# A vision tower on one core: announcing the closing branch of each engine's image loop

## The chip, the cores and the metric

The kernel runs on one core of a Trainium2 chip. The metric is the time of one execution in device microseconds. Three runs of the kernel before gave 5117.29, 5102.94 and 5099.24 us; their median is 5102.94 us.

## What is computed

64 images of 3 x 224 x 224 go through three stages, all in float32:

```python
# 1. tokens: each image and four copies shifted by 8 pixels, cut into 16x16 patches
patches = patches.transpose(0, 2, 4, 3, 5, 1).reshape(B, h * w, p * p * C5)   # 196 x 3840
h = (layernorm(patches) * ln_gamma + ln_beta) @ W.T + b                       # 196 x 192
# 2. attention, 12 heads of 64, on layernorm(h)
dots = einsum('bhid,bhjd->bhij', q, k) * scale
se = dots.mean(axis=1, keepdims=True)
dots = where(eye, -inf, dots); keep = top_k(dots, 147)                        # of 196, per row
h = h + softmax(where(keep, dots, -inf) + se) @ v @ w_out + b_out
# 3. a soft mixture of 8 experts with 4 slots each, on layernorm(h)
D, C = softmax(logits over tokens), softmax(logits over slots)
h = h + C-weighted(up(gelu(down(D-weighted tokens))))
```

The costly step is the choice of the 147 largest of 196 scores in every row of every head: the kernel takes the other 49 out, the diagonal by adding a large negative number and 48 in six rounds of eight.

## The kernel before

Each of the five engines has a program of its own, written out by hand; semaphores alone tie them together. An image's scores are ten groups ("slots", `g` = 0 to 9) of up to 128 rows x 2 x 196 columns. TensorE (PE) multiplies queries and keys into PSUM (`scores`, L431 to L437), ScalarE (ACT) copies them twice into SBUF (`copy_scores`, L731 to L735), and VectorE (DVE) goes through six rounds of MAX8 (L1201) and MATCH_REPLACE8 (L1206) per group, then writes the masked scores and their minimum (L1227). GpSimd (POOL) adds the heads' mean (L1000, L1005) ahead of that; ACT takes the exponential (L742), POOL divides by the sum (L1012, L1015), PE transposes (L448), ACT copies (L761), and PE multiplies with the values (L463). Four buffers in a ring carry the groups.

Each engine's program is software pipelined by hand. While image `b` is in the selection, PE computes the tokens of image `b + 1` (L352, L361) and their projections (L385, L394, L405), and the third stage of image `b - 1`. The tokens come back by ACT (`take_tokens`, L698, which scales them into `ys`) and POOL (`add_bias`, L979, which makes `h`); DVE takes the statistics of `h` between two rounds of the selection (`stats1`, L1148). ACT squares the image after that (L688). SyncE (SP) issues all transfers.

The order on each engine is that of `images(eng, body)` (L251): the body of image 0, a loop that runs on the engine alone, then the bodies of images 61 to 63. Two images make a turn, since buffers alternate with the image's parity. The loop runs over 1, 3, ... 59, so each engine has 30 turns and jumps back 29 times. At the end of a turn an engine adds 2 to its register, compares it with 61 and branches; nothing joins the engines there. SP has a loop of the same form for its transfers (L322). The loop's code is written out in full for two images: DVE's body is 2 x 9 calls of `select`, six rounds each, and the turn's first arithmetic on DVE is the MAX8 of 48 rows of `select(b, par, 0, ...)`. PE's first is L431, POOL's is L1000.

Of the kernel before, what the change touches and what calls it, by code (L numbers as in the profile page):

```python
# [20 lines left out]
B, CH, IMG = 64, 3, 224  # L21
# [61 lines left out]
def tower(nc, x, wcorner, wcenter, bgcorner, bgcenter, pickm, tok_b, count, countsq, wqkv, qscale, wout,  # L83
          attn_b, slotp, ffn_scale, wdown, bdown, wup, bup, emask, diag, ident, dupm, out):
    ctx = ExitStack()
    with ctx:
# [164 lines left out]
        def images(eng, body):  # L251

            body(0, 0, True, 2)
            with eng.Fori(1, B - 3, 2) as i:
                body(i, 1, False, 2)
                body(i + 1, 0, False, 2)
            for left in (2, 1, 0):
                body(B - 1 - left, (B - 1 - left) % 2, False, left)
# [6 lines left out]
        @block.sync  # L266
        def _(sp):
            sp.sem_inc(o_stored, 16)
            for dst, src in ((w_tok[:, :, 0:DIM], wcorner), (bg_corner[:], bgcorner), (w_center, wcenter), (bg_center[:], bgcenter),
                             (cnt[:], count), (cnt_sq[:], countsq), (pick[:], pickm), (tokb[:], tok_b)):  # L270
                sp.dma_start(dst, src).then_inc(tok_load, 16)

            def load(n):
                for c in range(CH):
                    r = c * WIN
                    inner = x[n, c, HALF:IMG - HALF, :].rearrange("(k j) w -> j k w", j=PATCH)
                    for dst, src in (
                        (xw[r:r + PATCH, 1:GRID, :], inner),
                        (xw[r + PATCH:r + WIN, 0:GRID - 1, :], inner),
                        (xw[r + HALF:r + PATCH, 0, :], x[n, c, 0:HALF, :]),  # L280
                        (xw[r + PATCH:r + PATCH + HALF, GRID - 1, :], x[n, c, IMG - HALF:IMG, :]),
                    ):
                        sp.dma_start(dst, src).then_inc(x_in, 16)

            def store(m):
                sp.wait_ge(o_ready, m + 2)
                sp.dma_start(out[m].rearrange("(i p) d -> p i d", i=2), o[:]).then_inc(o_stored, 16)

            def spread_q(n, par):

                sp.wait_ge(proj_out, n * UNITS + U_QK + PAIRS)
                for s in range(2):
                    rows = slice(s * DH, (s + 1) * DH)
                    for p in range(PAIRS):
                        sp.dma_start(qz[par][rows, p, :, s, :],
                                     qT[rows, p, 0:RC * DH].rearrange("k (c r) -> k c r", c=RC)).then_inc(q_spread, 16)
                    sp.dma_start(ql[par][rows, :].rearrange("p (a r) -> p a r", a=PAIRS)[:, :, s * REST:(s + 1) * REST],
                                 qT[rows, :, RC * DH:TOK]).then_inc(q_spread, 16)

            sp.wait_ge(init_pool, 1)  # L300
            load(0)
            for dst, src in ((idf[:], ident), (dstage, diag), (slot_w[:], slotp), (qs[:], qscale), (b_o[:], attn_b),
                             (w_qkv[:], wqkv), (dup[:], dupm), (w_o[:], wout), (fscale[:], ffn_scale),
                             (w_dn[:], wdown), (b_dn[:], bdown), (w_up[:], wup), (b_up[:], bup), (e_mask[:], emask)):
                sp.dma_start(dst, src).then_inc(wload, 16)
            spread_q(0, 0)
            sp.wait_ge(tok_mm, 1)
            sp.wait_ge(squared, 1)
            sp.wait_ge(sides, 1)
            load(1)  # L310

            def full(b, par, store_too):

                sp.wait_ge(tok_mm, b + 2)
                sp.wait_ge(squared, b + 2)
                sp.wait_ge(sides, b + 2)
                load(b + 2)
                spread_q(b + 1, 1 - par)
                if store_too:
                    store(b - 1)  # L320
            full(0, 0, False)
            with sp.Fori(1, B - 3, 2) as i:  # L322
                full(i, 1, True)
                full(i + 1, 0, True)
            full(B - 3, 1, True)
            spread_q(B - 1, 1)
            store(B - 3)
            store(B - 2)
            store(B - 1)
            sp.wait_ge(o_stored, 16 * (B + 1))  # L330
# [3 lines left out]
        def _(pe):  # L334
# [302 lines left out]
            spread_mean(0, 0, 1)  # L637

            images(pe, body)

# [12 lines left out]
        def _(act):  # L654
# [249 lines left out]
            for u in range(U_V):  # L904
                take_unit(0, 0, u)

            images(act, body)

            e = B - 1
# [12 lines left out]
        def _(pool):  # L922
# [164 lines left out]
            norm1(0, 0)  # L1087
            scale_slots()
            images(pool, body)
            e = B - 1  # L1090
            normalise(e, 1, SLOTN - 2)
# [237 lines left out]
```

## Time and profile before

| | |
|---|---|
| median of three runs | 5102.94 us |
| the profiled execution, from first to last instruction | 5104.9 us |
| DVE busy | 4858.5 us, 95% |
| PE busy | 4706.4 us, 92% |
| ACT busy | 3031.7 us, 59% |
| POOL busy | 2894.8 us, 57% |
| mean granted clock of PE | 0.966 |

The profile is that of one execution. "Busy" is time in which an engine's arithmetic ran; branches, register and semaphore instructions are not counted. An idle stretch is put down to what ended it: another engine's instruction, a DMA, or "issue" where nothing that the profile shows was awaited. The loop reaches from about 350 to 4830 us; ahead of it lie the loads, the preparation of the weights and image 0, behind it images 61 to 63.

### The profile page before, as it was taken

The page shows a single profiled execution, that of the slowest core. Times are in us where ns is not written, and L with a number is a line of the kernel's source. Part 1 is how long each engine was busy: PE and PEld are TensorE (multiplying, and loading weights), DVE is VectorE, ACT ScalarE, POOL GpSimd, SP SyncE. Part 2 cuts the span into 40 slices and gives each one's busy share as a digit, 9 for nine tenths or more (in the row PEclk, how much of TensorE's full clock was granted, in tenths as well). Part 3 has the DMA queues.
Part 4 walks back from the last instruction along what each step waited for, and adds up shares of the span by engine and source line. Part 5 has one row for each costly group of instructions (what it writes and reads, how often), then busy time and mean ns, then how long its engine had stood idle before and what let it go on. Part 6 is the DMA issues. An engine that isn't in the chain of part 4 may idle for free.

```text
span 5104.9 us, 109972 instructions
## 1 busy us (share of the span) xinstructions
PE 4706.4 (92%) x28684; PEld 3948.8 (77%) x28684; DVE 4858.5 (95%) x25009; ACT 3031.7 (59%) x8460; POOL 2894.8 (57%) x4758
## 2 busy tenths in 40 slices
PE   5899999999999999999999999999999999999995
PEld 4787887787887787787778777778777877878873
DVE  2899999999999999999999999999999999999996
ACT  2466566566566566566566566566565565665653
POOL 2555655655655655655655655555556556555553
PEclk8999999999999999999999999999999999999996
DMA  3121121111111112112112112112111211211110
GB/s 80 24 31 24 27 29 22 27 26 27 27 26 27 27 23 30 27 23 30 27 23 30 27 23 31 27 23 30 27 23 29 29 23 27 31 22 27 26 18 3
DMA packets 322794, 137.80 MB, mean 27 GB/s; under 512 B 222382, under 2 KB 321620, under 8 KB 321876
## 3 DMA queue, kind: packets, MB, share of 16 engines
q1 hardware_dynamic: 322100, 129.80, 17.5%
q8 instruction: 283, 4.64, 0.4%
q14 instruction: 411, 3.37, 0.2%
HBM read 81.53 MB, written 9.63 MB: 18 GB/s over the span
## 4 chain that ended last, share of the span: by engine, by line
DVE 70%; PE 14%; issue 8%; POOL 5%; ACT 2%; SPq 0%; DVEq 0%; DMA 0%; POOLq 0%; ACTq 0%
DVE sc L1206 34%; DVE m L1201 30%; PE TOKB L352 4%; DVE z L1227 3%; PE PROJ L385 1%; PE PROJ L405 1%; PE S L436 1%; PE AVB L463 1%; PE PTB L448 1%; DVE mn L1227 1%; PE S L431 1%; DVE bn L1148 1%; POOL z L1015 1%; POOL rv L1012 1%; DVE bn L1162 1%
## 5 line engine op out<-in xcount | busy, mean ns | idle before, releaser
L1206 DVE MATCH_REPLACE8 sc<-m,sc 128x196 f32<-128x196 f32 (+1 forms) x7296 | 2436.9, 337 | 0.0
L1201 DVE MAX8 m<-sc 128x8 f32<-128x196 f32 (+1 forms) x7296 | 2205.1, 341 | 123.9 <-issue 76.7
L1005 POOL TENSOR_TENSOR xs<-xs,se 128x392 f32<-128x392 f32 x576 | 586.5, 1018 | 1076.9 <-ACT xs L735 1076.9
L742 ACT ACTIVATE z<-z,mn 128x196 f32<-128x196 f32 (+1 forms) x1216 | 546.5, 455 | 410.1 <-DVE mn L1227 407.3
L352 PE MATMUL TOKB<-w_tok,x_side 128*98 128x193 f32 x3072 | 673.9, 373 | 0.0
L1012 POOL TENSOR_TENSOR rv<-rs,mone 128x2 f32<-128x2 f32 (+1 forms) x640 | 447.5, 699 | 398.1 <-ACT z L742 397.9
L352 PEld LDWEIGHTS TOKB<-w_tok,x_side 128*98 128x98 f32 x3072 | 649.5, 307 | 4.3
L1015 POOL TENSOR_SCALAR z<-z,rv 128x196 f32<-128x196 f32 (+1 forms) x1216 | 564.0, 475 | 63.6
L385 PE MATMUL PROJ<-xnT,w_qkv 96*128 96x196 f32 x3072 | 595.0, 346 | 0.8 <-ACT xnT L705 0.6
L352 PE MATMUL TOKB<-w_tok,xw 128*98 128x193 f32 x3072 | 563.1, 337 | 29.5 <-DVE w_tok L1128 20.0
L436 PE MATMUL S<-kT,qz 128*128 128x196 f32 x2304 | 570.8, 349 | 0.0
L352 PEld LDWEIGHTS TOKB<-w_tok,xw 128*98 128x98 f32 x3072 | 537.2, 254 | 39.7 <-DVE w_tok L1128 20.3
L385 PEld LDWEIGHTS PROJ<-xnT,w_qkv 96*128 96x128 f32 x3072 | 532.5, 199 | 27.6 <-issue 19.3
L761 ACT COPY pT<-PTB 98x256 f32<-98x256 f32 x1152 | 368.6, 372 | 298.3 <-PE PTB L448 287.4
L1206 DVE MATCH_VALUE_LOAD sc<-m,sc 128x8 f32 (+1 forms) x7296 | 490.5, 67 | 0.0
L448 PE MATMUL PTB<-idf,z 128*98 128x128 f32 (+1 forms) x2432 | 381.6, 278 | 68.8 <-issue 50.3
L448 PEld LDWEIGHTS PTB<-idf,z 128*98 128x98 f32 (+1 forms) x2432 | 264.4, 132 | 205.6 <-issue 200.8
L436 PEld LDWEIGHTS S<-kT,qz 128*128 128x128 f32 x2304 | 361.1, 194 | 77.8 <-issue 35.3
L1227 DVE CUSTOM_DVE_ANT_0 z<-sc,xs 128x196 f32<-128x196 f32 (+1 forms) x1216 | 411.3, 372 | 0.0
L405 PE MATMUL PROJ<-kT,qT 128*128 128x196 f32 (+1 forms) x1536 | 271.7, 333 | 103.8 <-ACT kT L709 103.8
L394 PE MATMUL PROJ<-w_qkv,xnT 96*98 96x384 f32 x1024 | 360.7, 496 | 0.0
L708 ACT ACTIVATE qT<-PROJ,qs 128x196 f32<-128x196 f32 x384 | 160.6, 418 | 305.3 <-PE PROJ L385 304.1
(164 smaller groups left out, 7855.5 us busy)
## 6 DMA issues: line engine op xcount, KB each, us to landing
xw<-in_x SPq DMA_DIRECT2D x384, 182.0 KB
qz<-qT SPq DMA_DIRECT2D x768, 48.0 KB, 2.1
out_tokens<-o SPq DMA_DIRECT2D x64, 147.0 KB
xw<-in_x SPq DMA_DIRECT2D x384, 7.0 KB
w_tok<-in_wcorner SPq DMA_DIRECT2D x1, 2304.0 KB
ql<-qT SPq DMA_DIRECT2D x128, 6.0 KB, 1.9
w_qkv<-in_wqkv SPq DMA_DIRECT2D x1, 1728.0 KB
xq<-in_wcenter SPq DMA_DIRECT2D x1, 1152.0 KB
```

Of the source, the lines that this page charges most:

```text
L352: mm(tok_view[:, ic, 0:DIM + 1], toks, w_tok[:, i, :], start=(i == 0), stop=(i == STEPS - 1))
L385: last = mm(bank[:, s * TOK:(s + 1) * TOK], w_qkv[:, kc, s * INNER + p * 128:s * INNER + (p + 1) * 128], xnT[:, kc, :], start=(kc == 0), s ...
L436: mm(o_ap, qz[par][:, p, c], kT[par][:, p, :], start=True, stop=False)
L448: last = nc.tensor.transpose(PTB[0:TC, jc * 256 + j * 128:jc * 256 + j * 128 + n_], z[ring(par, g)][0:n_, j, jc * TC:(jc + 1) * TC], idf[0 ...
L742: last = A(z[i][0:rows, j, :], z[i][0:rows, j, :], ACT.Exp, bias=mn[i][0:rows, j:j + 1], scale=-1.0, accum_out=rs[i][0:rows, j:j + 1])
L761: last = nc.scalar.copy(dst, src)
L1005: ins = P.tensor_tensor(t[:], t[:], m_, ALU.add)
L1012: step(P.tensor_tensor(rv[i][0:rows, 0:cols], rs[i][0:rows, 0:cols], mone[0:rows, 0:cols], ALU.pow), 1)
L1015: last = P.tensor_scalar(t, t, rv[i][0:rows, j:j + 1], 1.0, ALU.mult, ALU.mult)
L1201: V.max(top[0:rows, t, :], t_sc[0:rows, j, :]).then_inc(steps, 1)
L1206: V.match_replace(out=t_sc[0:rows, j, :], in_to_replace=top[0:rows, t, :], in_values=t_sc[0:rows, j, :], imm_value=-BIG).then_inc(steps, 1)
L1227: last = V.tensor_tensor_reduce(out=z[i][0:rows, j, :], in0=sc[i][0:rows, j, :], in1=xs[i][0:rows, j, :], scale=-1.0, scalar=HIGHEST, op0= ...
```

## The change

Each loop is opened by a call that takes one more argument. On the five engines that is five instructions in the program, run 30 times each. Nothing else differs; the engines' instructions, their order and the semaphores are the same.

```diff
@@ -252,7 +252,7 @@
             body(0, 0, True, 2)
-            with eng.Fori(1, B - 3, 2) as i:
+            with nc.Fori(1, B - 3, 2, engines=bass.OrderedEngineSet([eng.engine]), hint_back_edge=True) as i:
                 body(i, 1, False, 2)
                 body(i + 1, 0, False, 2)
             for left in (2, 1, 0):
@@ -319,7 +319,7 @@
             full(0, 0, False)
-            with sp.Fori(1, B - 3, 2) as i:
+            with nc.Fori(1, B - 3, 2, engines=bass.OrderedEngineSet([sp.engine]), hint_back_edge=True) as i:
                 full(i, 1, True)
                 full(i + 1, 0, True)
             full(B - 3, 1, True)
```

## Rows read from the trace of the kernel before

**Rows 1.** The page: busy us per engine; the chain's shares by engine.

```profile
PE 4706.4 (92%) x28684; PEld 3948.8 (77%) x28684; DVE 4858.5 (95%) x25009; ACT 3031.7 (59%) x8460; POOL 2894.8 (57%) x4758
DVE 70%; PE 14%; issue 8%; POOL 5%; ACT 2%; SPq 0%; DVEq 0%; DMA 0%; POOLq 0%; ACTq 0%
```

**Rows 2.** DVE's waits, 350 to 4850 us: total us, times, longest us.

```profile
DVE m L1201 <- issue: 76.7, 29, 2.8
DVE bn L1148 <- POOL h L979: 13.1, 21, 1.6
```

**Rows 3.** DVE's timeline at four jumps: start us, us, instruction, [idle before].

```profile
359.89 0.07 DVE L1227 DVE_READ_ACCUMULATOR2_ANT mn<- 128x1 f32 x1
362.58 0.36 DVE L1201 MAX8 m<-sc 48x8 f32<-48x196 f32 x1 [2.62 <-issue]
...
2519.69 0.62 DVE L1201 MAX8 m<-sc 48x8 f32<-48x196 f32 x2 [2.55 <-issue]
...
2672.71 0.62 DVE L1201 MAX8 m<-sc 48x8 f32<-48x196 f32 x2 [2.85 <-issue]
...
4679.90 0.89 DVE L1201 MAX8 m<-sc 48x8 f32<-48x196 f32 x3 [2.57 <-issue]
```

**Rows 4.** DVE's timeline between the two images of a turn.

```profile
437.58 0.08 DVE L1227 DVE_READ_ACCUMULATOR2_ANT mn<- 128x1 f32 x1
437.58 0.89 DVE L1201 MAX8 m<-sc 48x8 f32<-48x196 f32 x3
```

**Rows 5.** Instruction queues, whole run, then 359.5 to 364 us: packets, MB, share.

```profile
q8 instruction: 283, 4.64, 0.4%
q14 instruction: 411, 3.37, 0.2%
...
q14 instruction: 3, 0.02, 1.8%
```

**Rows 6.** POOL's timeline: across a jump, then between a turn's two images.

```profile
358.15 0.60 POOL L1000 TENSOR_TENSOR xs<-xs,se 48x196 f32<-48x196 f32 x1 [0.64 <-POOL xq L955]
...
436.27 0.60 POOL L1000 TENSOR_TENSOR xs<-xs,se 48x196 f32<-48x196 f32 x1 [0.25 <-POOL xq L955]
```

**Rows 7.** PE's timeline: after a jump, then between a turn's two images.

```profile
350.60 3.87 PE L431 MATMUL S<-kT,ql 128*48 128x196 f32 x12 [1.46 <-issue]
...
427.58 2.19 PE L431 MATMUL S<-kT,ql 128*48 128x196 f32 x12
```

**Rows 8.** L431, two images: ns min/median/max; stretches: us, busy by engine, PEclk, DMA.

```profile
L431 PE MATMUL S<-kT,ql x15: 329/534/534, 350.9 to 428.1; 128*48 128x196 f32 x15
L431 PE MATMUL S<-kT,ql x15: 329/329/362, 427.9 to 504.1; 128*48 128x196 f32 x15
...
346.00:349.00 3.00, 2.68 (x14) 1.37 (x12) 3.00 (x18) 2.71 (x5) 1.46 (x3) 1.00 0.02 5
352.00:355.00 3.00, 3.00 (x13) 1.85 (x12) 3.00 (x16) 1.58 (x6) 2.57 (x1) 0.65 0.19 51
```

**Rows 9.** POOL's and DVE's timelines where h meets its statistics, two images.

```profile
2538.85 1.05 POOL L979 TENSOR_TENSOR h<-ys,bvec 98x384 f32<-98x384 f32 x1 [0.54 <-ACT ys L698]
2540.16 0.61 DVE L1148 BATCH_NORM_STATS2 bn<-h 98x6 f32<-98x192 f32 x2
...
2613.99 1.00 POOL L979 TENSOR_TENSOR h<-ys,bvec 98x384 f32<-98x384 f32 x1 [0.53 <-ACT ys L698]
2615.11 0.60 DVE L1148 BATCH_NORM_STATS2 bn<-h 98x6 f32<-98x192 f32 x2
```

**Rows 10.** ACT's timeline across a jump.

```profile
349.55 2.80 ACT L688 ACTIVATE xq<-xw 96x3136 f32<-96x3136 f32 x1
352.26 0.62 ACT L761 COPY pT<-PTB 98x256 f32<-98x256 f32 x2
```

**Rows 11.** Line L1227 on DVE, whole run: ns min/median/max.

```profile
L1227 DVE CUSTOM_DVE_ANT_0 z<-sc,xs x1216: 316/346/1971, 124.4 to 5059.5; 128x196 f32<-128x196 f32 x164, 48x196 f32<-48x196 f32 x10
```

## What I predicted, before the changed kernel ran

> **What bounds the kernel now.** I read the busy table and the chain of work first [rows 1]. VectorE (DVE) is busy for 4858.5 of the profile's 5104.9 us, 95%, and holds 70% of the chain; TensorE (PE) is busy for 92% and holds 14%. So DVE is the bound, with PE close behind it. I then asked for DVE's waits between 350 and 4850 us, which is the loop alone [rows 2]. There are only two kinds. One is 76.7 us in 29 pieces of at most 2.8 us, all ahead of the same instruction (the first MAX8 of an image), put down to "issue": nothing that the profile shows was awaited. The other is 13.1 us in 21 pieces, the statistics of the next image (L1148) waiting for POOL's h.
>
> The loop runs over images 1 to 60 in pairs: 30 turns, so 29 jumps back. 29 is also the number of those issue waits, and the timeline of DVE shows where they stand [rows 3]: the last instruction of a turn ends at 359.96 us (359.89 + 0.07), and the first MAX8 of the next turn starts at 362.58 after 2.62 us of idle time; three more of the 29 are 2.55, 2.85 and 2.57 us. The mean is 76.7 / 29 = 2.645 us. The first MAX8 of the *second* image of the same turn stands at the same place of the program without a jump ahead of it, and starts the moment its predecessor has been issued, with no idle time [rows 4]. So the 2.645 us belong to the jump and not to the start of an image.
>
> What the jump waits for shows in the DMA part [rows 5]. The instruction stream itself comes in by two queues, in packets of 4.64 MB / 283 = 16 KB and 3.37 MB / 411 = 8 KB. Between 359.5 and 364 us, round one of DVE's jumps, three packets of the second queue land. I read the stall as the time in which the code at the loop's head is brought in again; that is a reading of rows that stand side by side, not a releaser that the profile names.
>
> **The change, part by part.** It adds one instruction at the head of each turn on each of the five engines (30 turns each) and ties the closing branch to it. No arithmetic, wait or transfer of data is moved.
>
> DVE's jumps. What can go is the 2.645 us less what a jump costs when its code is at hand. POOL shows such a jump: its wait ahead of L1000 is 0.64 us across the jump and 0.25 us at the same place in mid-turn [rows 6], so its jump costs 0.39 us. That is the upper bound for what is left on DVE per jump. The lower bound is nothing: DVE's sequencer is ahead of its arithmetic, as the missing gap of [rows 4] shows. For the added instruction no row has a price; I bound it between nothing, if it is issued under the last arithmetic of the old turn, and once more POOL's 0.39 us, which holds a register addition, a compare, a jump and the turn's first register instructions, so more than one instruction. I take 0.25 us for branch and hint together, nearer the lower ends because part of both lies under DVE's last two instructions. That leaves 2.645 - 0.25 = 2.395 us per jump, and 29 x 2.395 = 69.5 us. The bounds are 29 x 2.645 = 76.7 us and 29 x (2.645 - 0.78) = 54 us.
>
> The Trainium skill prices a compare-and-branch at about 108 ns (Advanced Engine Details and Errata, "Control Flow Timing"); with that alone left over, an estimate from the page would be 29 x (2.645 - 0.108) = 73.6 us. POOL's row has more than that for its jump, and I go by the row.
>
> PE's jumps. PE idles 1.46 us ("issue") ahead of its first matmul of a turn and none at the same place in mid-turn [rows 7]. It loses more than that: the granted clock falls from 1.00 to 0.65 in the three us after the idle time, and those matmuls take 534 ns (median) in the image after the jump against 329 ns in the other [rows 8], which goes with 1.2 against 2.4 GHz; the twelve of them take 3.87 us instead of 2.19 us [rows 7]. So a jump costs PE 1.46 + 1.68 = 3.1 us. This matters because PE's results are just in time. In a turn without any DVE wait, POOL's h ends at 2539.90 us and DVE asks for it at 2540.16; in the turn's other image it is 2614.99 against 2615.11 [rows 9]. The cover is 0.26 and 0.12 us. POOL began both after waiting for ACT's ys, and that comes out of PE's token product, so h hangs on PE. If DVE alone came 2.4 us sooner, it would wait about 2.1 us of that for h. With PE's 3.1 us gone too, h comes earlier by more than DVE does, and the cover holds. The image in mid-turn, which has no jump on any engine, keeps pace today at these margins; after the change the other image is like it.
>
> ACT's, POOL's and SP's jumps I cost at nothing. ACT's falls under the 2.80 us square: the next copy starts at 352.26 us, before the square ends at 352.35 [rows 10]. If that cover were gone, at most one stall like DVE's would stand in ACT, which is busy 59%. POOL has no stall to lose; a hint of up to 0.39 us there delays its chain into PE, and POOL is busy 57% [rows 1], so it recovers before the next wait. SP only issues transfers, and no DVE wait in the loop names a DMA [rows 2].
>
> After its last turn the loop is left by a branch that was announced as taken. Between nothing and one stall of 2.8 us may be lost there once per engine; I take 1 us on DVE.
>
> The sum against the profiled time: 5104.9 - 69.5 + 1 = 5036.4 us. The profiled execution is 2 us longer than the median of the three runs, 5102.94 (5099.24 to 5117.29), so I carry the same 68.5 us over: 5102.9 - 68.5 = 5034.4, rounded to 5034 us (-1.3%).
>
> What is late next: from first to last jump the mean turn is (4679.90 - 362.58) / 28 = 154.2 us, while the one from 2519.69 to 2672.71 takes 153.0, or 152.7 with both its stalls at 2.55 [rows 3]. So some 1.5 us of a mean turn, 43 us over 29, are other waits: the 13.1 us for h, and masked sums (L1227) that now and then take up to 1971 ns instead of 346 [rows 2, 11]. I leave them as they are. Since PE gains 0.7 us more than DVE per jump, up to half may go too, and that is my lower end: 5034 - 7 - 22 = 5005. My upper end for this case is 5103 - 54 + 3 = 5052, and with a few us of new waits 5055.
>
> **The rivals.** *The hint changes nothing* (12 in 100). The mark stands a whole turn ahead of its branch. At that moment the head's code is at hand, so nothing need be fetched, and it can be overwritten before the branch comes. Then all 29 stalls stay, and the added instruction costs 0 to 0.39 us in 30 turns: 5103 to 5115, I say 5106. For it: no row shows that anything but a jump itself starts a fetch of old code. Against it: the head is fetched again within the stall [rows 5], which is just what an announced target could have ahead. The Trainium skill calls prefetch "purely sequential" (Runtime: NRT & Kernel Launch, "Instruction fetch mechanics"), and by that rule this rival is the outcome; no run here shows yet whether a marked branch is an exception.
>
> *DVE's stall goes and PE's stays* (6 in 100). PE's queue is served in packets of another size [rows 5], and its body is the longest, so the hint could serve one and fail the other. Then a wait for h takes the place of the stall: DVE keeps about 0.26 us of each 2.4 us [rows 9], 29 x 0.26 = 7.5 us, so 5095, up to 5098 with the hint's price.
>
> *Slower: the announced code displaces what comes next* (8 in 100). If the hint acts where it stands, at the head, the packet that it brings takes the place of the code that follows, and DVE meets a stall there. It decides as soon as the displaced code is wanted before it has come again; the price is one more stall of 2.645 us in each of 30 turns, +79 us: 5182. For it: after a jump two more packets follow the first within 4.5 us [rows 5], so there is traffic to collide with. Against it: DVE has no issue wait elsewhere in the loop [rows 2], so today's fetching ahead has room.
>
> **How the numbers follow.** My forecast has 74 in 100, of which nearly all lie between 5005 and 5055; the rivals have 12, 6 and 8. To leave no more than 20 in 100 out, the range goes on to 5098, which takes in the second rival and what lies between: 5005 to 5098. About 0.5% (25.5 us) is what a measurement of this kernel can tell from no change. Below 5077.4: my forecast's 74 and 2 from partial success, 76. Within: 16 (all of the first rival, most of the second). Above: 8.
>
> **What would show it right or wrong.** DVE's waits should have no line of 29 issue waits, or one with at most 0.4 us each, 11 us in all, for the 76.7. PE's wait ahead of L431 should go, its matmuls there should take 329 ns in both images, and the clock should be 1.00 across the jump. If the DVE line stays at about 2.6 us, the first rival holds. If it goes and DVE's wait for h grows from 13 to some 70 us, it is the second, and PE's L431 should then still be slow. Issue waits of 2 us or more at a new place of DVE's turn mean the third. The forecast also falls if the stretched sums of L1227 grow by what the jumps give back.

## The result, and the profile after

| kernel | median us (runs) | lowest to highest |
|---|---|---|
| before | 5103.06 (6) | 5087.2 to 5117.29 |
| after | 5062.99 (6) | 5061.75 to 5093.02 |

The ratio is 0.9938, with a 95% interval of 0.9911 to 0.9965: the change makes the kernel faster by 0.6%. The medians lie 40 us apart, 0.8%, and the means, 5102.3 and 5070.9 us, 31 us. I had forecast 1.3%, 68.5 us. The times of the changed kernel fall into two groups: four of the six lie between 5061 and 5064 us, the other two at 5082 and 5093, and the profiled execution is that last one (its span is 5091.2 us). So I profiled the changed kernel a second time, and that execution had a span of 5059.1 us. Both are read below, since they lose the expected time in two different ways.

First the busy table and the chain's shares by engine, from the page of the profile of after (span 5091.2 us).

```profile
PE 4668.7 (92%) x28684; PEld 3939.3 (77%) x28684; DVE 4916.7 (97%) x25009; ACT 3036.2 (60%) x8460; POOL 2846.7 (56%) x4758
DVE 54%; PE 32%; issue 6%; ACT 3%; POOL 3%; SPq 0%; DMA 0%; DVEq 0%; POOLq 0%; ACTq 0%
```

Against [rows 1] DVE executes the same 25009 instructions, but is busy for 4916.7 us instead of 4858.5: 58.2 us more for the same work. Its waits between 350 and 4850 us (total us, times, longest us), again of after (the window holds the 29 jumps; the loop itself begins at 206 us, not at about 350 as I wrote ahead of the result):

```profile
DVE m L1201 <- issue: 11.6, 29, 0.4
DVE sc L1206 <- issue: 1.8, 1, 1.8
DVE bn L1148 <- POOL h L979: 0.6, 1, 0.6
```

The 29 issue waits of [rows 2] have gone from 76.7 us to 11.6, 0.40 us each, and the waits for h from 13.1 to 0.6. At one jump, in DVE's timeline of after (start us, us, instruction, idle time ahead of it), beside [rows 3]:

```profile
362.19 0.07 DVE L1227 DVE_READ_ACCUMULATOR2_ANT mn<- 128x1 f32 x1
362.70 0.62 DVE L1201 MAX8 m<-sc 48x8 f32<-48x196 f32 x2 [0.44 <-issue]
```

So the waits give back 65.1 + 12.5 = 77.6 us, and 1.8 us comes new, once, where the loop is left. The rest has to stand in the busy time, and one line holds it. These are the groups of L1227, the masked sums (count, busy us, mean ns, idle time ahead), first from the page of before:

```profile
L1227 DVE CUSTOM_DVE_ANT_0 z<-sc,xs 128x196 f32<-128x196 f32 (+1 forms) x1216 | 411.3, 372 | 0.0
```

The same group in the page of after:

```profile
L1227 DVE CUSTOM_DVE_ANT_0 z<-sc,xs 128x196 f32<-128x196 f32 (+1 forms) x1216 | 472.7, 423 | 0.0
```

And in the groups of the second profile of after:

```profile
L1227 DVE CUSTOM_DVE_ANT_0 z<-sc,xs 128x196 f32<-128x196 f32 (+1 forms) x1216 | 423.0, 382 | 0.0
```

The median sum takes 346 ns in all three, so the growth by 472.7 - 411.3 = 61.4 us is in a few long ones. Counted in the traces: before has 16 sums of more than 700 ns, which hold 21.9 us beyond 346 ns each; after has 82, with 81.5 us. Every one of the 82 begins while an addition of POOL runs that began ahead of it (55 in L979, 26 in L1005, one in L955 ahead of the loop), and ends 0.22 us after the end of an addition. Of the 16 of before, 14 stand in L979. The books of the first profile then close: -65.1 - 12.5 + 1.8 + 61.4 = -14.4 us against a span that went from 5104.9 to 5091.2, by -13.7. In the second profile of after the sums lose less and the waits for h more, as DVE's waits there show:

```profile
DVE bn L1148 <- POOL h L979: 15.7, 29, 0.8
DVE m L1201 <- issue: 11.6, 29, 0.4
```

Where a long sum comes from is to be seen in one timeline, of all engines, of after:

```profile
2144.68 0.99 POOL L979 TENSOR_TENSOR h<-ys,bvec 98x384 f32<-98x384 f32 x1 [0.55 <-ACT ys L698]
2144.90 0.99 DVE L1227 CUSTOM_DVE_ANT_0 z<-sc,xs 128x196 f32<-128x196 f32 x1
...
2145.63 1.13 POOL L1005 TENSOR_TENSOR xs<-xs,se 128x392 f32<-128x392 f32 x1
...
2145.82 1.16 DVE L1227 CUSTOM_DVE_ANT_0 z<-sc,xs 128x196 f32<-128x196 f32 x1
2146.92 0.08 DVE L1227 DVE_READ_ACCUMULATOR2_ANT mn<- 128x1 f32 x1
```

POOL's addition for h, with two inputs, begins 0.22 us ahead of DVE's sum, which has two inputs as well, and the sum ends 0.22 us after the addition, with 0.99 us instead of 0.35. POOL's next two-input addition, L1005, begins before the second sum and stretches that to 1.16 us. In the kernel before, the same place looked like this (DVE's timeline, image of [rows 9]):

```profile
2538.41 0.35 DVE L1227 CUSTOM_DVE_ANT_0 z<-sc,xs 128x196 f32<-128x196 f32 x1
2538.68 0.36 DVE L1227 CUSTOM_DVE_ANT_0 z<-sc,xs 128x196 f32<-128x196 f32 x1
```

There h's addition began at 2538.85 us, 0.17 us after the second sum had begun, and no sum grew. It is not the same image as the one above. The same image in after (timeline of all engines):

```profile
2528.72 1.00 POOL L979 TENSOR_TENSOR h<-ys,bvec 98x384 f32<-98x384 f32 x1 [0.55 <-ACT ys L698]
2529.14 1.77 DVE L1227 CUSTOM_DVE_ANT_0 z<-sc,xs 128x196 f32<-128x196 f32 x1
```

POOL's addition, which began 0.44 us behind the first of the two sums, begins 0.42 us ahead of it: it has moved by 0.86 us, and the sum takes 1.77 us. Other images moved by other amounts: over the 60 images of the loop the median is 0.85 us earlier, 51 moved earlier and 9 later. The traces have h's addition ahead of the sum that is nearest to it in 17 images of before, 56 of after, and 20 of the second profile of after. Ahead of the first of the two sums it is in 14, 56 and 20, and exactly these images have a long sum.

The Trainium skill describes the rule (SBUF — State Buffer, "Who interferes with whom"): a DVE instruction with two inputs in SBUF takes its second one through a read interface that it shares with GpSimd, so it contends with a GpSimd instruction that reads SBUF; the shared ports are an exclusive lock, and "Issue order, not op shape, decides who blocks". The trace agrees for POOL's wide additions: 0.99, 1.16 and 1.77 us beside 0.35. It does not show it for POOL's two-input operations on two columns: 132 sums of after begin within L1012 or L1041, which last some 0.7 us, and their median is 341 ns.

PE's part came out as described. After a jump its first matmuls (PE's timeline of after, beside [rows 7]) have no idle time ahead and take as long as in mid-turn, and the granted clock is 1.00 from 346 to 355 us:

```profile
351.44 2.19 PE L431 MATMUL S<-kT,ql 128*48 128x196 f32 x12
```

### The profile page after: what moved, and what is told of

Same layout as the page of the kernel before. It is cut to its first block, busy times and chain, and to the rows that moved or that the text cites. A ratio compares the mean times of both kernels' runs of the same rounds, so it can differ in the third digit from the quotient of the medians.

```text
span 5091.2 us, 110122 instructions
## 1 busy us (share of the span) xinstructions
PE 4668.7 (92%) x28684; PEld 3939.3 (77%) x28684; DVE 4916.7 (97%) x25009; ACT 3036.2 (60%) x8460; POOL 2846.7 (56%) x4758
## 4 chain that ended last, share of the span: by engine, by line
DVE 54%; PE 32%; issue 6%; ACT 3%; POOL 3%; SPq 0%; DMA 0%; DVEq 0%; POOLq 0%; ACTq 0%
DVE sc L1206 26%; DVE m L1201 22%; PE TOKB L352 10%; PE PROJ L385 4%; DVE z L1227 3%; PE AVB L463 2%; PE S L436 2%; PE PTB L448 2%; PE PROJ L405 2%; PE PROJ L394 2%; PE S L431 1%; PE PROJ L418 1%; ACT x_side L678 1%; PE TOKB L361 1%; DVE bn L1148 1%
## 5 line engine op out<-in xcount | busy, mean ns | idle before, releaser
L1206 DVE MATCH_REPLACE8 sc<-m,sc 128x196 f32<-128x196 f32 (+1 forms) x7296 | 2437.4, 337 | 1.8 <-issue 1.8
L1201 DVE MAX8 m<-sc 128x8 f32<-128x196 f32 (+1 forms) x7296 | 2205.8, 341 | 59.2 <-ACT xs L735 47.7
L1005 POOL TENSOR_TENSOR xs<-xs,se 128x392 f32<-128x392 f32 x576 | 589.5, 1023 | 938.4 <-ACT xs L735 938.2
L1012 POOL TENSOR_TENSOR rv<-rs,mone 128x2 f32<-128x2 f32 (+1 forms) x640 | 439.6, 687 | 447.9 <-ACT z L742 447.9
L1015 POOL TENSOR_SCALAR z<-z,rv 128x196 f32<-128x196 f32 (+1 forms) x1216 | 529.7, 447 | 63.6
L385 PEld LDWEIGHTS PROJ<-xnT,w_qkv 96*128 96x128 f32 x3072 | 546.1, 204 | 21.3 <-issue 19.3
L1206 DVE MATCH_VALUE_LOAD sc<-m,sc 128x8 f32 (+1 forms) x7296 | 492.4, 67 | 0.0
L1227 DVE CUSTOM_DVE_ANT_0 z<-sc,xs 128x196 f32<-128x196 f32 (+1 forms) x1216 | 472.7, 423 | 0.0
```

Of the source, the lines that this page charges most:

```text
L385: last = mm(bank[:, s * TOK:(s + 1) * TOK], w_qkv[:, kc, s * INNER + p * 128:s * INNER + (p + 1) * 128], xnT[:, kc, :], start=(kc == 0), s ...
L1005: ins = P.tensor_tensor(t[:], t[:], m_, ALU.add)
L1012: step(P.tensor_tensor(rv[i][0:rows, 0:cols], rs[i][0:rows, 0:cols], mone[0:rows, 0:cols], ALU.pow), 1)
L1015: last = P.tensor_scalar(t, t, rv[i][0:rows, j:j + 1], 1.0, ALU.mult, ALU.mult)
L1201: V.max(top[0:rows, t, :], t_sc[0:rows, j, :]).then_inc(steps, 1)
L1206: V.match_replace(out=t_sc[0:rows, j, :], in_to_replace=top[0:rows, t, :], in_values=t_sc[0:rows, j, :], imm_value=-BIG).then_inc(steps, 1)
```

## The experiments

All versions are made from the kernel after or before. "Hint on DVE alone" means this, in the kernel before:

```
-        def images(eng, body):
+        def images(eng, body, hint=False):
...
-            with eng.Fori(1, B - 3, 2) as i:
+            with nc.Fori(1, B - 3, 2, engines=bass.OrderedEngineSet([eng.engine]), hint_back_edge=hint) as i:
...
-            images(dve, body)
+            images(dve, body, True)
```

The wait that I call *hold* makes POOL add the bias for the next h only once DVE has ended the sums of group 2 of the image (`selected` counts the groups that DVE has finished, `SLOTN` = 10 per image, so the 3 stands for groups 0 to 2):

```
             def add_bias(n):
                 pool.wait_ge(tok_ys, n + 1)
+                if not zero(n):
+                    pool.wait_ge(selected, (n - 1) * SLOTN + 3)
                 P.tensor_tensor(h[:], ys[:], bvec[:], ALU.add).then_inc(tok_h, 1)
```

It shifts the lines: with hold, L979, L1201 and L1227 are L981, L1203 and L1229. Ratios are to the kernel before on the same chip, with 95% intervals; spans are of one execution each. pe_hold, pe_dve_hold and collide2 ran on another chip than the rest of the table.

| label | hints on | hold | median us | ratio | span of the profile, us |
|---|---|---|---|---|---|
| again | all five | no | 5080.2 | 0.9928 [0.9914, 0.9941] | 5059.1 |
| dve_only | DVE | no | 5099.63 | 0.9959 [0.9944, 0.9974] | 5105.4 |
| pe_only | PE | no | 5164.77 | 1.0089 [1.0074, 1.0105] | 5164.2 |
| after_hold | all five | yes | 5018.17 | 0.9806 [0.9793, 0.9819] | 5018.7 |
| before_hold | none | yes | 5091.24 | 0.9961 [0.9948, 0.9975] | 5085.9 |
| dve_hold | DVE | yes | 5068.62 | 0.9917 [0.9902, 0.9933] | 5069.3 |
| pe_hold | PE | yes | 5156.81 | 1.0078 [1.0061, 1.0095] | 5154.8 |
| pe_dve_hold | PE, DVE | yes | 5020.49 | 0.9811 [0.9794, 0.9827] | 5019.6 |
| collide | all five | other release | 5023.94 | 0.9828 [0.9813, 0.9843] | 5025.2 |
| collide2 | all five | other release | 5067.71 | 0.9902 [0.9885, 0.9918] | 5066.2 |

My theory by now was that the hint gives what I forecast, and that the gain is taken back by POOL's additions, which begin ahead of DVE's sums. The rivals were that the hint is worth less than the issue waits say, and that PE, whose share of the chain has grown from 14 to 32%, has become the bound.

**The changed kernel once more (again).**

> The changed kernel once more, unedited. Collision theory (what the jumps give back is lost where POOL's add that makes h, L979, and the add behind it, L1005, run into DVE's masked sums, L1227, because PE's results now come earlier against DVE): some 80 sums of over 700 ns in the whole run wherever the time is near 5091 us, and clearly fewer, with waits for h or clock falls in their place, if an execution near 5062 us is profiled. Rival, the price of the hint: about 11 us of issue waits at the jumps, whatever the time. Time 5062 to 5093 us.

The ratio is 0.9928, beside 0.9938. Its profile is the second one read above, with 23 sums over 700 ns. It is the only one of the five executions near 5061 us; the other four lie between 5077 and 5084, so the profile is not that of its median.

**One engine's hint at a time (dve_only, pe_only).**

> The hint on DVE's loop alone. Collision theory, with the second rival of the prediction inside it: DVE's issue waits fall from 76.7 to about 12 us, PE keeps its 1.4 us stall and the slow matmuls behind it, h comes no earlier, so DVE waits for it: some 50 to 60 us of L1148 waits in 29 turns, no more stretched sums than before (16), time 5090 to 5100 us. Rival (the gain is lost elsewhere and not by PE's timing): the same gain as with all five hints, 5062 to 5090 us.

> The hint on PE's loop alone. Collision theory: DVE keeps its 76.7 us of stalls, PE's stall and its slow matmuls go, h comes 3 us earlier in the image behind the jump; the waits for h (13 us in the loop) go there and more sums are stretched than the 16 of before, by 1.2 to 1.6 us each, 20 to 40 us in all: time 5105 to 5130 us, slower than before. Rival (PE's gain is worth something to DVE by itself): 5085 to 5100 us, through the waits for h that go.

With DVE's hint alone, DVE's waits between 350 and 4850 us are these:

```profile
DVE bn L1148 <- POOL h L979: 57.3, 32, 3.0
DVE m L1201 <- issue: 11.6, 29, 0.4
```

And this one of PE's, over the whole run of dve_only, is left as it was before:

```profile
PE S L431 <- issue: 42.1, 29, 1.7
```

DVE's stalls are gone as in after, PE's stand, and the wait for h takes the place of DVE's: 57.3 us where [rows 2] have 13.1. The gain is 0.4%. This is what the second of my rivals described, made by hand. It priced the gain at 7.5 us; measured are 17.5, since on this chip the kernel before takes 5117.14 us and dve_only 5099.63. So h does hang on PE's jump, and the two hints are worth little apart. One part of my expectation failed: I had seen no more long sums coming than the 16 of before, and there are 31, in the loop all in images of mid-turn. POOL's addition runs ahead of DVE's sums there without PE's hint too.

With PE's hint alone the kernel is 0.9% *slower*. I had expected a loss, but from sums that grow (they hold 423.6 us, 12.3 more than before), and I had expected the waits for h to go. They grew instead, by 39.9 us; the two make 52 of the 59 us by which the profiled span is longer. DVE's waits between 350 and 4850 us:

```profile
DVE m L1201 <- issue: 76.4, 29, 2.9
DVE bn L1148 <- POOL h L979: 53.0, 27, 2.5
```

One of PE's waits in the same window of pe_only:

```profile
PE AVB L463 <- ACT pT L761: 61.1, 29, 2.5
```

The timelines of ACT and PE where one of these 29 stands:

```profile
1620.59 0.46 ACT L742 ACTIVATE z<-z,mn 48x196 f32<-48x196 f32 x1 [8.38 <-DVE mn L1227]
...
1621.81 2.91 PE L463 MATMUL AVB<-pT,v 98*64 98x196 f32 x16 [2.21 <-ACT pT L761]
```

And the stretch behind it (us, busy us of PE, PEld, DVE, ACT and POOL, granted clock, DMA share, GB/s):

```profile
1625.00:1628.00 3.00, 3.00 (x6) 1.23 (x6) 3.00 (x17) 0.68 (x2) 1.61 (x4) 0.50 1.16 123
```

PE, which no longer stalls at its own jump, runs into DVE's: DVE's sums come late by its jump, ACT waits 8.38 us for them, and PE 2.21 us for ACT's copy pT. This wait ahead of L463 stands 29 times in the loop, 61.1 us, where before had 6 pieces and 5.2 us, and after it the granted clock is 0.50, 1.2 GHz, over the stretch shown. PE's idle time has not gone but moved, and the waits for h behind it have grown; that the low clock there is what makes h late is read from this one place, not tested alone.

**Hold, with and without the hints (after_hold, before_hold).**

> The changed kernel with one more wait: POOL makes h (L979) only once DVE has written the masked sums of its second selection (group 2), so L979 and the add behind it can't fall on those sums. Collision theory: no sum over 700 ns in the loop, the 82 stretched ones (81.5 us over the usual 346 ns) go, h ends about when DVE asks for it (waits of 0 to 0.3 us), time 5000 to 5020 us. Rival (the stretched sums only show a wait for something else, PE or the clock): DVE waits as long at L1148 or at another line, and the time stays at 5060 to 5090 us or rises.

> No hint on any engine, but the same added wait as in after_hold: h is made after DVE's group-2 sums. Collision theory: the 16 stretched sums of before go, the stalls stay, so against after_hold (5018 us, with 11.6 us of issue waits at the jumps) the difference is the stalls alone: 76.7 - 11.6 = 65 us, time 5075 to 5090 us. Rival (the added wait does it all, the hint is worth nothing once h comes late enough): 5015 to 5030 us.

The place of the collision in after_hold, in the timeline of all engines:

```profile
2118.25 0.34 DVE L1229 CUSTOM_DVE_ANT_0 z<-sc,xs 128x196 f32<-128x196 f32 x1
...
2118.53 0.35 DVE L1229 CUSTOM_DVE_ANT_0 z<-sc,xs 128x196 f32<-128x196 f32 x1
...
2119.04 1.00 POOL L981 TENSOR_TENSOR h<-ys,bvec 98x384 f32<-98x384 f32 x1 [1.60 <-DVE mn L1229]
...
2120.07 0.62 DVE L1150 BATCH_NORM_STATS2 bn<-h 98x6 f32<-98x192 f32 x2
```

DVE's waits in after_hold between 350 and 4850 us:

```profile
DVE m L1203 <- issue: 11.6, 29, 0.4
DVE bn L1150 <- POOL h L981: 4.7, 8, 1.9
```

And the group of the sums:

```profile
L1229 DVE CUSTOM_DVE_ANT_0 z<-sc,xs 128x196 f32<-128x196 f32 (+1 forms) x1216 | 392.1, 356 | 0.0
```

POOL waits 1.60 us, h still ends ahead of the statistics in most images, and in none of the 60 does it begin ahead of the nearest sum. The sums fall from 472.7 to 392.1 us, by 80.6. The span is 72.5 us shorter than that of the first profile of after, and DVE's busy time 74.7 us (4842.0 against 4916.7). Against the second profile of after, on the same chip, the span is 40.4 us shorter: the sums lose 30.9 us there and the waits for h 11.0. The kernel is 1.9% faster than before: this one wait on POOL adds 0.9928 - 0.9806 = 1.2%, more than the change itself brought.

Without hints hold brings only 0.4%, since before loses little to collisions: its sums fall by 19.6 us, to 391.7, and the span by 19.0. (The time, 5091.24 us, is just above the 5075 to 5090 that I expected.) The two profiles with hold differ by 5085.9 - 5018.7 = 67.2 us, the medians, of two sessions, by 73.1, and the ratios by 0.9806 / 0.9961 = 0.9844, 1.6%. So with the sums out of POOL's way the hint is worth what I had forecast for it, 68.5 us, or somewhat more. The rival that it is worth less falls. That PE bounds the changed kernel falls too: in after all of DVE's waits between 350 and 4850 us come to 14.0 us, of which 0.6 can hang on PE, and after_hold, with the same instructions on PE, takes 1.2% less time.

**Which hints carry it (dve_hold, pe_dve_hold, pe_hold).**

> The hint on DVE's loop alone, with the added wait. If PE's jump (1.46 us idle and 1.68 us of slow matmuls) is on the path once DVE's stall is gone: DVE waits for h behind each jump, some 50 us in 29 turns as in dve_only (57.3 us), no stretched sums, time 5060 to 5080 us. Rival (PE has room, and the waits for h in dve_only came from collisions and clock falls): 5018 to 5030 us.

> The hint on the loops of PE and DVE, none on ACT, POOL and SP, with the same wait. If the three other hints are worth nothing, as the prediction put them: as after_hold, 5015 to 5022 us, ACT's stall under its square. Rival: without its hint ACT is late behind the jump, and PE or DVE waits for it: 5030 to 5080 us.

> The hint on PE's loop alone, with the wait that keeps L979 off the sums. It tells why PE's hint alone made the kernel 0.9% slower. If the slow clock did it (PE's idle time moves from the jump, 1.4 us, to L463 behind it, 2.1 us, where it waits for ACT and ACT for the stalled DVE, and the clock falls for longer): no stretched sums, PE's waits at L463 and DVE's waits for h stay, 5110 to 5150 us, clearly slower than before_hold (5091). Rival, the stretched sums did it: as before_hold, 5080 to 5095 us.

The hints of ACT, POOL and SP bring nothing: pe_dve_hold has 0.9811, after_hold 0.9806. Of the other two, neither is worth much without its partner. In spans: none 5085.9 us, DVE 5069.3, PE 5154.8, both 5019.6. DVE's hint brings 16.6 us alone and 135.2 beside PE's; PE's costs 68.9 us alone and brings 49.7 beside DVE's. (These are single executions, on two chips; the ratios of the table say the same.) The waits tell why. Those of DVE in dve_hold, 350 to 4730 us:

```profile
DVE bn L1150 <- POOL h L981: 54.6, 31, 2.9
DVE m L1203 <- issue: 11.6, 29, 0.4
```

The same in pe_hold:

```profile
DVE m L1203 <- issue: 76.8, 29, 2.9
DVE bn L1150 <- POOL h L981: 61.6, 28, 2.5
```

In before_hold the wait for h is 10.8 us in 18 pieces. With either hint alone it grows by 44 to 51 us; with both it is 3.7. And pe_hold settles pe_only: it has a single sum over 700 ns and is still 0.8% slower, so the loss is not made by the sums. (At 5156.81 us it is larger than the 5110 to 5150 that I expected.) PE waits 66.3 us ahead of L463 there, in 29 pieces, and the mean granted clock from 350 to 4730 us is 0.96, against 1.00 in after_hold.

**Moving the collision by hand (collide, collide2).**

> The changed kernel with the added wait put earlier by one step: POOL makes h when DVE has ended the last replacement of the second selection, so L979 and L1005 start with DVE's group-2 sums in every image. Collision theory: some 60 or more sums over 700 ns, 1.3 to 2.0 us lost per image, 62 images: 80 to 125 us more than after_hold, 5100 to 5140 us, slower than the changed kernel itself. Rival (a stretched sum is only the place where an unavoidable wait shows): no more than the changed kernel, 5060 to 5090 us.

> As collide, but DVE gives the word as soon as its second selection's last replacements are issued, some 0.3 us earlier, so that POOL's L979 begins ahead of DVE's first group-2 sum and not 0.05 us behind it. Theory: of a POOL add and a DVE sum, the one that begins first runs and the other waits to its end; in collide it was DVE that began first, so POOL's L979 was stretched (1.54 us instead of 1.00) and DVE lost nothing. Then here DVE's sums wait: 60 or more of over 700 ns, 1.0 to 2.0 us per image, 5080 to 5140 us. Rival (the stretched sums of the changed kernel come from PE's lateness, not from POOL's adds): few stretched sums, 5018 to 5030 us as in collide.

Both take after and release POOL's addition by a semaphore of its own at a fixed place of DVE's program, right at the sums of group 2. collide has both added lines on DVE, collide2 not the first:

```
             def add_bias(n):
                 pool.wait_ge(tok_ys, n + 1)
+                if not zero(n):
+                    pool.wait_ge(chosen, n)
...  DVE, in select, ahead of the masked sums:
+                if u == 1:
+                    dve.wait_ge(steps, done - len(tiles) + 1)
+                    dve.sem_inc(chosen, 1)
```

I had wanted POOL to come first in collide, and missed; the time lies below both of the ranges that I expected. In its timeline (L982 and L1233 are the L979 and L1227 of after) DVE's sum follows 0.05 us behind the start of POOL's record, and it is POOL's addition that is held:

```profile
2119.02 1.54 POOL L982 TENSOR_TENSOR h<-ys,bvec 98x384 f32<-98x384 f32 x1 [0.71 <-DVEq L1229]
2119.07 0.34 DVE L1233 CUSTOM_DVE_ANT_0 z<-sc,xs 128x196 f32<-128x196 f32 x1
...
2119.34 0.35 DVE L1233 CUSTOM_DVE_ANT_0 z<-sc,xs 128x196 f32<-128x196 f32 x1
```

The addition takes 1.54 us there instead of 1.00 (its median over the run is 1536 ns), the sums their usual 0.34 and 0.35; 9 sums are long, and the time is 5023.94 us. In collide2 the release comes earlier by about one replacement of DVE (L1206, 0.34 us in after): 27 sums are long, they hold 37.0 us beyond 346 ns each, and the median is 5067.71. By the ratios that is 0.7% of the time, some 38 us, for a third of a microsecond in the order of the two and the same work on both engines. It was fewer than the 60 long sums that I had expected, and the time lies below my 5080 to 5140 us. The trace shows why: in 22 of the loop's 60 images POOL's addition begins ahead of the sums, and each of the 22 has a long one; in the other 38 it begins behind the first sum, and none of these has. Why it comes later in these 38 stays open.

## Why the prediction was right and where it failed

The sign was right and the size was wrong: 40 us between the medians instead of 68.5. That the range held the time was luck: nearly all of my forecast lay between 5005 and 5055 us, and 5063 is inside the range only because I had drawn it out to 5098 for the second rival, which is not what happened.

- *DVE's jumps.* Right. 29 x 2.395 = 69.5 us was to go, in a range of 54 to 76.7; 65.1 went, since 0.40 us is left per jump and not 0.25. That is POOL's price for its jump with code at hand [rows 6] nearly to the digit. I had called that row the upper bound of the branch alone and had chosen a value below it; to take the row itself would have been better. The Trainium skill gives some 108 ns for a compare-and-branch (Advanced Engine Details and Errata, "Control Flow Timing"); the trace has 0.40 us for branch, hint and what stands around them.
- *PE's jumps, and h just in time.* Right. PE's wait ahead of L431 is gone, and the twelve matmuls take 2.19 us at the jump too [rows 7, 8]. dve_only and dve_hold show what I had argued from the cover of 0.12 to 0.26 us [rows 9]: without PE's hint DVE waits for h instead.
- *ACT, POOL and SP at nothing.* Right, by pe_dve_hold (with hold). POOL's wait ahead of L1000 is 0.67 us at the jump of [rows 6], where it was 0.64.
- *The loop's exit.* I took 1 us on DVE, between nothing and 2.8. It is the 1.8 us ahead of L1206, once.
- *The rivals.* The hint does act, so the first is out. The second did not occur in the change, but dve_only is its picture. Of the third there is no sign: DVE has no issue wait of 2 us at a new place.
- *What is late next.* Here the prediction failed. I found the 43 us of other waits in 29 turns, named the long sums of L1227 [rows 11] as part of them, and wrote "I leave them as they are". My only case for a change was that "up to half may go too", since PE gains 0.7 us more than DVE per jump. I counted an earlier h as a gain only. What the runs show instead is that POOL's addition for h moves from behind DVE's sums to ahead of them, in 56 images instead of 14, and the sums grow by 61.4 us in the first profile of after. In [rows 9] h's addition starts at 2538.85 us; had I asked for DVE's timeline there, I would have seen the sums at 2538.41 and 2538.68, and so a margin of 0.44 us behind the first, which the measured shift of 0.86 us turns round. I looked at what h comes too late for, and not at what it comes too early for. PE's 0.7 us does not give the size of the shift: images differ, and in dve_only, without PE's hint, the addition runs ahead in 21 images. The price was in the trace as well: in before the 14 images with the addition ahead hold 20.2 us of long sums, 1.44 us each, and by that price the 42 images more would be an estimated 61 us. [rows 11] show sums of up to 1971 ns, and I did not look for what runs on POOL beside them. The sentence that the forecast falls if the sums grow named the danger without a price.

What the term is worth: with hold, which takes the collision out on both sides, the hint gives 67.2 us between the profiled spans, beside 68.5 forecast. Without hold the sums alone take 61.4 us back in the first profile of after, of which the waits for h return 12.5. In the second the sums take 423.0 - 411.3 = 11.7, and the waits for h another 15.7 - 13.1 = 2.6, where hold's pair of profiles has 6.1 us of those waits go (10.8 to 4.7). The books of the second: -65.1 + 1.8 + 11.7 + 2.6 = -49.0 us, against a span shorter by 5104.9 - 5059.1 = 45.8, of executions of two sessions. So near 5060 us, where four of the first six times lie, 22.7 of the 68.5 us are missing: 14.3 by the sums and the waits for h, 4.4 by jumps that cost 0.40 us and not 0.25, 0.8 by the loop's exit, and 3.2 that these rows do not place.

Open are two things. Why executions of the same changed kernel fall into two groups is not settled: the mean granted clock of the runs near 5062 us is 0.963 to 0.964 and of those above 5075 us 0.969 to 0.973, so by the two profiles PE loses more in one group and the sums lose less, but what chooses between them no run shows. And hold also takes away most of the clock's falls; the mean from 350 to 4730 us is 1.00 in after_hold, and 0.99 and 0.98 in the two profiles of after. PE's waits at L376 for POOL become rarer with it (between 350 and 4850 us 69.2 us in 57 pieces in after, 4.4 in 26 in after_hold), but the second profile has fewer of them than the first, 27.5 us in 21, at the lower clock; so they do not explain it alone. The gain of hold does not rest on it: DVE's sums and its waits for h account for 41.9 us where the span fell by 40.4, so a higher clock can have helped only through the waits for h.

## What to carry to other kernels

A hint for the closing branch pays on the engine that bounds the loop and on the engine that feeds it just in time, together: here, with POOL's order fixed by hold, 66 us for the two, 17 for DVE alone, and a loss of 69 for PE alone. After a stall is taken out, list which operations of other engines move against the bounding one and by how much, and look in its timeline at what they will then meet, on the early side as well as on the late one. A wide operation on POOL that has slack can be made to wait for DVE's two-input operation; here that one wait, at no cost in work, turned 0.7% into 1.9%.

## What I had not expected of the hardware

The instruction queues, from the DMA part of the page of after (packets, MB, share):

```profile
q14 instruction: 239, 1.96, 0.1%
q8 instruction: 22, 0.36, 0.0%
```

The same of pe_only:

```profile
q14 instruction: 412, 3.37, 0.2%
q8 instruction: 22, 0.36, 0.0%
```

And of dve_only:

```profile
q8 instruction: 283, 4.64, 0.4%
q14 instruction: 384, 3.15, 0.2%
```

I had thought that the hint only brings the same packets earlier. Instead q8 falls from the 283 packets of [rows 5] to 22, with PE's hint alone too, 261 packets or 9 per jump less; dve_only keeps 283, so q8 is PE's queue. q14 falls from 411 to 239. Between 359.5 and 364 us, where before had three packets, after has one. The traces do not show how the head's code is at hand without them. The Trainium skill calls prefetch "purely sequential" (Runtime: NRT & Kernel Launch, "Instruction fetch mechanics"); the measurement differs for a branch that is announced: 0.40 us are left of 2.65.

The other surprise is that the engine that comes second in a collision of two-input operations shows the wait as busy time. The 97% of DVE in after, more than the 95% of before, look like a better filled engine and are partly a blocked one.
